# Transformer layer with conditioned norms: all engine programs in another order, the middle loops written out

## The diff under test

The function `schedule` and each engine's `part` are gone. Each engine has one flat list instead; the hardware loops over groups become Python loops, so that each group is emitted with constants. The order differs on every engine, in the head, in the middle groups and in the tail. The transposed second norm of sequence 1 (`turn_x2`) goes to another bank than that of sequence 0, and its wait for `h2_lo_done` is dropped. The load of the norm weights has a semaphore of its own, for which the first conditioning product no longer waits. The matmuls without use are pairs of 256 columns in f16 on a tile of their own.

```diff
-        def schedule(engine, part):
-
-
-            part(1, 0, None, True)
-            with engine.Fori(2, G - 1) as g:
-                part(g, g - 1, g - 2, True)
-            part(G - 1, G - 2, G - 3, False)
-            part(None, G - 1, G - 2, False)
...
+        def x2_bank(t):
+
+            return mlp_ps[:, 2 if second(t) else 3, 0]
...
-            with sp.Fori(2, G) as g:
+            for g in range(2, G):
                 sp.wait_ge(ld_xT, 16 * g - 16)
                 sp.wait_ge(ld_x, 16 * g - 16)
                 load_group(g)
-            with sp.Fori(0, G - 1) as g:
+            for g in range(0, G - 1):
...
-            act.dma_start(lnw_sb[:], ln_w).then_inc(ld_cond, 16)
+            act.dma_start(lnw_sb[:], ln_w).then_inc(ld_lnw, 16)
...
+            def warm_pair():
+
+                for half in range(2):
+                    nc.tensor.matmul(mlp_bank[1][:, half * TOK:(half + 1) * TOK], warm[:, 0:P], warm[:], start=True, stop=True)
+
             def keep_warm(n):
 
                 for _ in range(n):
-                    nc.tensor.matmul(mlp_bank[1], wqkv_hi[:, 0, 0:P],
-                                     wqkv_hi[:].rearrange("p c n -> p (c n)")[:, 0:2 * TOK], start=True, stop=True)
+                    warm_pair()
...
-                    wait(pe, h2_lo_done, t)
                 if pairs is not None:
                     wait(pe, m_done, pairs)
                 for c in range(C):
-                    mm = nc.tensor.transpose(mlp_ps[:, 3, 0, c * S:(c + 1) * S], x2n[:, s, c * P:(c + 1) * P], ident_sb[:])
+                    mm = nc.tensor.transpose(x2_bank(t)[:, c * S:(c + 1) * S], x2n[:, s, c * P:(c + 1) * P], ident_sb[:])
...
-                pe.wait_ge(*((ld_tw2, 16) if n else (ld_cond, 48)))
+                pe.wait_ge(*((ld_tw2, 16) if n else (ld_cond, 32)))
...
             turn_context(1, True)
             project_out(1, True)
             turn_qk(2)
+            keep_warm(4)
+            scores(2)
             turn_x2(0, 0, None)
-            keep_warm(2)
-            scores(2)
             project_qkv(3, 1)
-            keep_warm(2)
             turn_x2(1, 1, None)
-            schedule(pe, part)
+            keep_warm(4)
+            turn_probs(2, 0)
+            mlp_piece(0, 0, True)
+            mlp_piece(0, 1, True)
+            turn_probs(2, 1)
+            mlp_piece(0, 2, True)
+            context(2, 0)
+            mlp_piece(0, 3, True)
+            context(2, 1)
+            mlp_piece(0, 4, True)
+            turn_qk(3)
...
+            for g in range(2, G - 1):
+                turn_probs(2 * g, 0)
+                mlp_piece(g - 2, 20, True)
+                turn_probs(2 * g, 1)
+                turn_x2(2 * g - 1, 1, NPAIR * (g - 2 + 1))
+                mlp_piece(g - 2, 21, True)
+                mlp_piece(g - 2, 22, True)
+                mlp_piece(g - 2, 23, True)
+                context(2 * g, 0)
+                mlp_piece(g - 1, 0, True)
+                turn_qk(2 * g + 1)
+                context(2 * g, 1)
+                mlp_piece(g - 1, 1, True)
+                mlp_piece(g - 1, 2, True)
+                mlp_piece(g - 1, 3, True)
+                turn_context(2 * g, True)
+                scores(2 * g + 1)
+                mlp_piece(g - 1, 4, True)
+                mlp_piece(g - 1, 5, True)
+                project_out(2 * g, True)
+                project_qkv(2 * g + 2, 0)
+                turn_probs(2 * g + 1, 0)
+                mlp_piece(g - 1, 6, True)
+                mlp_piece(g - 1, 7, True)
+                turn_probs(2 * g + 1, 1)
+                mlp_piece(g - 1, 8, True)
+                mlp_piece(g - 1, 9, True)
+                mlp_piece(g - 1, 10, True)
+                mlp_piece(g - 1, 11, True)
+                context(2 * g + 1, 0)
+                turn_x2(2 * g, 0, NPAIR * (g - 1) + 2)
+                mlp_piece(g - 1, 12, True)
+                turn_qk(2 * g + 2)
+                context(2 * g + 1, 1)
+                mlp_piece(g - 1, 13, True)
+                mlp_piece(g - 1, 14, True)
+                turn_context(2 * g + 1, True)
+                scores(2 * g + 2)
+                mlp_piece(g - 1, 15, True)
+                mlp_piece(g - 1, 16, True)
+                project_out(2 * g + 1, True)
+                mlp_piece(g - 1, 17, True)
+                project_qkv(2 * g + 3, 1)
+                mlp_piece(g - 1, 18, True)
+                mlp_piece(g - 1, 19, True)
...
+            for g in range(2, G - 1):
+                p_low(2 * g, 0)
+                norm2_low(2 * g - 1)
+                finish(g - 2, 0)
+                p_low(2 * g, 1)
+                context_sums(2 * g, 0)
+                norm1_low(2 * g + 2, 0)
+                finish(g - 2, 1)
+                context_sums(2 * g, 1)
+                normalise(2 * g, 0)
+                normalise(2 * g, 1)
+                row_max(2 * g + 1, 0)
+                c_low(2 * g)
+                row_max(2 * g + 1, 1)
+                residual(2 * g)
+                norm1_low(2 * g + 3, 1)
+                silu(g - 1, 0)
+                gated(g - 1, 0)
+                p_low(2 * g + 1, 0)
+                rope(2 * g + 2, 0)
+                norm2(2 * g, 0)
+                silu(g - 1, 1)
+                gated(g - 1, 1)
+                p_low(2 * g + 1, 1)
+                norm2_low(2 * g)
+                context_sums(2 * g + 1, 0)
+                context_sums(2 * g + 1, 1)
+                normalise(2 * g + 1, 0)
+                normalise(2 * g + 1, 1)
+                silu(g - 1, 2)
+                gated(g - 1, 2)
+                row_max(2 * g + 2, 0)
+                c_low(2 * g + 1)
+                silu(g - 1, 3)
+                residual(2 * g + 1)
+                row_max(2 * g + 2, 1)
+                gated(g - 1, 3)
+                norm2(2 * g + 1, 1)
+                rope(2 * g + 3, 1)
...
+                tanh_of_pair(g - 1, 0)
+                c_high(2 * g)
+                norm1_high(2 * g + 3, 1, g + 1)
+                exps(2 * g + 1, 0)
+                exps(2 * g + 1, 1)
+                p_high(2 * g + 1, 0)
+                square2(2 * g, 0)
+                qkv_out(2 * g + 2, 0)
+                tanh_of_pair(g - 1, 1)
+                p_high(2 * g + 1, 1)
+                qk_high(2 * g + 2)
+                high_of_pair(g - 1, 0)
...
             residual(0)
+            weight_high(W_VECTOR[3:4])
             c_low(1)
             residual(1)
             norm2(0, 0)
-            norm1_low(3, 1)
+            norm1_low(4, 0)
+            row_max(2, 0)
             norm2(1, 1)
-            row_max(2, 0)
+            norm2_low(0)
             row_max(2, 1)
-            norm2_low(0)
+            norm2_low(1)
             rope(3, 1)
-            norm2_low(1)
-            schedule(dve, part)
+            p_low(2, 0)
```

More of the change, by code:

```diff
@@ L349, in weight_low @@
                     nc.gpsimd.tensor_tensor(lo, wide, hi.bitcast(F32), ALU.subtract).then_inc(w_lo_pool, 1)
[L351 to L378, removed]
             def o_weight_low():
@@ L401, in _ @@
+            rstd2_of(0, 0)
+            rstd2_of(1, 1)
             split_v(2)
             weight_low(range(3, 4))
-            qk_low(2)
+            rstd1_of(4, 0)
             weight_low(range(4, 5))
-            rstd2_of(0, 0)
-            rstd2_of(1, 1)
-            rstd1_of(3, 1)
+            rope_sum(3)
             weight_low(range(5, 6))
+            qk_low(3)
             weight_low(range(6, 7))
-            rope_sum(3)
             weight_low(range(7, 8))
-            schedule(pool, part)
+            weight_low(range(8, 9))
@@ new lines, in _ @@
+            split_v(3)
+            rstd1_of(5, 1)
+            weight_low(range(9, 10))
+            rope_sum(4)
+            rstd2_of(2, 0)
+            qk_low(4)
+            low_of_pair(0, 0)
+            low_of_pair(0, 1)
+            weight_low(range(10, 11))
+            low_of_pair(0, 2)
+            split_v(4)
+            weight_low(range(11, 12))
+            rstd2_of(3, 1)
+            low_of_pair(0, 3)
+            rope_sum(5)
+            for g in range(2, G - 1):
+                qk_low(2 * g + 1)
+                rstd1_of(2 * g + 2, 0)
+                split_v(2 * g + 1)
+                rstd2_of(2 * g, 0)
+                rope_sum(2 * g + 2)
+                qk_low(2 * g + 2)
+                low_of_pair(g - 1, 0)
+                split_v(2 * g + 2)
+                low_of_pair(g - 1, 1)
+                low_of_pair(g - 1, 2)
+                rstd1_of(2 * g + 3, 1)
+                rstd2_of(2 * g + 1, 1)
+                low_of_pair(g - 1, 3)
+                rope_sum(2 * g + 3)
@@ L415, in _ @@
+            qk_low(15)
+            split_v(15)
+            low_of_pair(6, 0)
+            rstd2_of(14, 0)
+            low_of_pair(6, 1)
+            low_of_pair(6, 2)
+            rstd2_of(15, 1)
+            low_of_pair(6, 3)
+            low_of_pair(7, 0)
+            low_of_pair(7, 1)
+            low_of_pair(7, 2)
         @block.scalar
@@ L517, in high_of_pair @@
```

(341 more changed lines are left out.)

133 lines of the change are left out of this document (46 added, 87 removed).

## The program it belongs to

```python
# x: 16 x 128 x 256, 8 query heads of width 32 on one key/value head, inner width 1024
def ada_rms(x, t, w, tw):
    n = x * jax.lax.rsqrt(jnp.mean(jnp.square(x), axis=-1, keepdims=True) + EPS)
    scale = t @ tw.T
    return n * (w * (1.0 + scale))[:, None, :]
...
res = x
h = ada_rms(x, time_emb, ln1_w, ln1_tw)
q, k, v = h @ Wq.T, h @ Wk.T, h @ Wv.T      # split in heads
q, k = apply_rope(q, pos_ids), apply_rope(k, pos_ids)
scores = einsum('bkgsd,bktd->bkgst', q, k) / sqrt(HD)
ctx = einsum('bkgst,bktd->bkgsd', softmax(scores), v)
x = res + ctx @ Wo.T
res = x
h = ada_rms(x, time_emb, ln2_w, ln2_tw)
return res + jax.nn.silu(h @ Wg.T) * (h @ Wu.T) @ Wd.T
```

## The kernel as it stood

| what | value |
|---|---|
| median of 3 runs | 256.02 us (254.08 to 256.75) |
| profiled execution, own time | 253.96 us |
| its span, first to last instruction | 252.2 us |
| TensorE matmul busy | 234.6 us (93%), 2203 matmuls |
| DVE, ACT, POOL busy | 186.8, 171.0, 116.0 us |
| chain that ended last, by engine | PE 59%, ACT 17%, DVE 12%, issue 9%, DMA 2% |
| TensorE busy in 210 to 220 us (straight code after the loop) | 10.00 of 10 us |
| mean granted TensorE clock | 0.980 of full speed |

### One profiled run, no edit

The page is one execution under the profiler, slowest core; times in us unless marked ns, Lnnn a source line. Parts: engine busy times, 40 slices in busy tenths (PEclk is TensorE's granted clock), DMA queues, the critical chain, the costliest instruction groups (busy, mean ns, idle before and its releaser), DMA issues.

```text
span 252.2 us, 6895 instructions
## 1 busy us (share of the span) xinstructions
PE 234.6 (93%) x2203; PEld 217.3 (86%) x2203; DVE 186.8 (74%) x468; ACT 171.0 (68%) x471; POOL 116.0 (46%) x208
## 2 busy tenths in 40 slices
PE   6887776999799999999999999999999999999995
PEld 2665555999799998999999999999899999998995
DVE  6588877578977778778786888778877877675352
ACT  4789778876677768676957776776867695652231
POOL 0455976149661647146434536163714651243240
PEclk9799995899999999999999999999999999999999
DMA  6894442000001000100010000000010001000101
GB/s 188 291 406 145 122 132 83 0 3 1 3 1 44 0 3 1 42 0 0 0 42 0 0 0 27 14 0 0 0 42 0 0 0 45 0 3 0 42 3 42
DMA packets 6400, 10.86 MB, mean 43 GB/s; under 512 B 1136, under 2 KB 2032, under 8 KB 6256
## 3 DMA queue, kind: packets, MB, share of 16 engines
q1 hardware_dynamic: 5952, 10.32, 11.6%
q10 hardware_dynamic: 432, 0.34, 0.6%
HBM read 8.55 MB, written 2.10 MB: 42 GB/s over the span
## 4 chain that ended last, share of the span: by engine, by line
PE 59%; ACT 17%; DVE 12%; issue 9%; DMA 2%; ACTq 1%; DVEq 0%
PE mlp_ps L659 13%; PE mlp_ps L661 12%; PE mlp_ps L660 12%; ACT probs L472 7%; PE half_ps L729 5%; DVE raw_max L965 3%; PE half_ps L720 2%; DVE h_lo L929 2%; DVE minus_max L968 2%; PE half_ps L738 2%; PE mlp_ps L774 2%; DMA lnw_sb<-in_ln_w_dram 2%; ACT m_hi L517 2%; ACT wgu_sb L512 1%; ACT q_st L466 1%
## 5 line engine op out<-in xcount | busy, mean ns | idle before, releaser
L659 PE MATMUL mlp_ps<-h_hi,wgu_hi 128*128 (+1 forms) x256 | 76.3, 298 | 0.0
L660 PE MATMUL mlp_ps<-h_lo,wgu_hi 128*128 (+1 forms) x256 | 72.3, 282 | 0.0
L661 PE MATMUL mlp_ps<-h_hi,wgu_lo 128*128 (+1 forms) x256 | 72.2, 282 | 0.0
L472 ACT ACTIVATE probs<-half_ps,minus_max,unscale 128x128 f32<-128x128 f32 x120 | 45.2, 466 | 21.9 <-DVE minus_max L968 21.9
L339 POOL TENSOR_TENSOR m_lo<-wgu_sb,m_hi 128x512 fp32r<-128x512 f32 x31 | 40.0, 1289 | 42.7 <-ACT m_hi L517 42.7
L659 PEld LDWEIGHTS mlp_ps<-h_hi,wgu_hi 128*128 128x128 f32 x256 | 48.4, 189 | 1.4
L660 PEld LDWEIGHTS mlp_ps<-h_lo,wgu_hi 128*128 128x128 f32 x256 | 48.6, 190 | 0.0
L661 PEld LDWEIGHTS mlp_ps<-h_hi,wgu_lo 128*128 128x128 f32 x256 | 48.5, 189 | 0.0
L1034 DVE SCALAR_TENSOR_TENSOR wgu_sb<-wgu_sb,mlp_ps 128x512 f32<-128x512 f32 x32 | 22.0, 687 | 34.5 <-ACT wgu_sb L512 34.5
L659 PE MATMUL mlp_ps<-wd_hi,m_hi 128*128 128x256 f32 x128 | 38.0, 297 | 0.0
L660 PE MATMUL mlp_ps<-wd_lo,m_hi 128*128 128x256 f32 x128 | 35.9, 281 | 0.0
(11 more groups left out here) (154 smaller groups left out, 541.5 us busy)
## 6 DMA issues: line engine op xcount, KB each, us to landing
wgu_sb<-in_wgu_dram SPq DMA_DIRECT2D x2, 1024.0 KB, 7.3
xT_sb<-in_xT_dram SPq DMA_DIRECT2D x7, 256.0 KB, 3.0
x_sb<-in_x_dram SPq DMA_DIRECT2D x7, 256.0 KB, 3.1
out_dram<-x_sb SPq DMA_DIRECT2D x7, 256.0 KB, 2.0
wd_sb<-in_wd_dram SPq DMA_DIRECT2D x1, 1024.0 KB, 10.5
tw_sb<-in_tw_dram SPq DMA_DIRECT2D x2, 256.0 KB, 3.6
wqkv_sb<-in_wqkv_dram ACTq DMA_DIRECT2D x1, 320.0 KB, 3.5
x_sb<-in_x_dram SPq DMA_DIRECT2D x2, 128.0 KB, 3.4
```

What stands on the lines that cost most here:

```text
L472: e = nc.scalar.activation(probs[:, h], head_bank(t, i)[:, (h % HH) * S:(h % HH + 1) * S], ACT.Exp, bias=minus_max[:, h:h + 1], scale=unsc ...
L659: nc.tensor.matmul(out_ap, a_hi, b_hi, start=first, stop=False)
L660: nc.tensor.matmul(out_ap, a_hi, b_lo, start=False, stop=False)
L661: return nc.tensor.matmul(out_ap, a_lo, b_hi, start=False, stop=last)
```

## Expected

TensorE was taken to bound the kernel once the MLP runs. Gains of 2.4 + 0.8 + 1.7 + 1.0 = 5.9 us, with about 0.5 more and perhaps 1.2 less, gave 5.2 us: 250.8 us, range 246.5 to 255.0.

## Timing with the edit

Run time went down by 3.9%.

The changed kernel takes 245.54 us (median of 4 runs, 244.94 to 246.22), beside 255.84 us before (254.08 to 256.75): a ratio of 0.9606, with a 95% interval of 0.9548 to 0.9664. That is 10.3 us faster, and under the lower end of the range. The profiled execution took 245.66 us, with a span of 243.8 us.

The account below looks back on a forecast made before the run.

Parts of the forecast that it names:

- 0.5 us forecast: Middle groups: a gain of about 0.5 us, added to the sum of 5.9 us.
- the cap on what constants and order could win behind the head: Loop: with the same useful matmuls, at most about 0.3 us in each of five iterations, 1.5 us in all.
- the wait of 2.4 us for the shared bank: Ahead of the loop: TensorE's wait for the second norm's low part, from two sequences sharing one bank, goes: 2.4 us.
- the allowance for new waits: Reordered head: perhaps 1.2 us of new waits, taken off the gain.
- 0.8 us for the norm weights: Ahead of the loop: most of the first conditioning product's 0.9 us wait for the norm weights goes: 0.8 us.
- 1.0 us for 60 to 70 us: In 60 to 70 us TensorE idled 1.4 us while DVE was busy; finer steps should save about 1 us.
- The term of the clock: Behind the 2.4 us wait: TensorE's clock, 0.73 for 10 us, no longer falls; 1.5 to 2 us back, 1.7 summed.
- the straight code behind the loop was already as dense: Behind the loop: the straight code was held as dense as the loop; the gain was placed ahead of the loop.
- The feared loss: Softmax becomes the limit: 1.5 us wait in each of six groups, no head gain, 265 us; unlikely (over 1% slower: 0.09).

## Afterwards

### Why the prediction was wrong

The forecast was 250.8 us (246.5 to 255.0), a gain of 5.2 us; measured were 245.54 us, a gain of 10.3 us. The direction, and that most of the gain lies ahead of the middle groups, came true. Of some 5 us missed, 1.9 lie in the head (4.7 us forecast, 6.6 measured) and 3.3 behind it (0.5 us forecast, 3.8 measured). The largest failure is the cap on what constants and order could win behind the head.

**The main cause is that MLP pieces now fill TensorE's waits for the softmax of sequence 2; the second cause is the written-out loops.** With the new head and the old loop and tail the kernel took 249.35 us, so the head is worth 6.6 us of the 10.3. When in the changed kernel only five MLP pieces were moved back behind the attention of sequence 2, on TensorE alone, it took 252.23 us, 6.7 us more. So this one placement is enough to lose the head's gain; whether it would win that much in the old head was not run. What it fills is a wait of 2.0 us for the exponentials and two shorter ones for the low part of the probabilities. The clock has a share: without the placement the granted clock was 0.50 of full speed (1.2 of 2.4 GHz) from 45 to 50 us, after TensorE had been busy for 1.91 us of the 5 us before; with it the clock was 1.00 there. Moving the pieces back also delays the next scores, and the shares were not measured apart. With the new order throughout, writing the loops out is worth 3.3 us more (248.86 us with hardware loops, 245.54 without).

**The step that took the wait of 2.4 us for the shared bank at its face value failed.** The forecast put 2.4 us on the second bank. With that bank alone the kernel before took 255.9 us, a ratio of 0.9991 (0.9941 to 1.0041): nothing that shows, and by the interval at most 1.5 us. TensorE then waited 3.5 us from 36 to 50 us, where it had waited 3.3 us, and all of it for the softmax of the next sequence; the clock in 40 to 50 us was 0.68. In the kernel before, the next steps on TensorE's list waited for the softmax in any case, and no work that was ready stood ahead of them. That the head's sum came out near (4.7 us forecast after the allowance for new waits, 6.6 measured) is luck: its largest term was worth nothing by itself, and filling the softmax waits was not in it. The terms of 0.8 us for the norm weights and of 1.0 us for 60 to 70 us were not run by themselves.

**The term of the clock was read from one execution.** The forecast gave back 1.5 to 2 us from the profiled execution's 10 us at a mean of 0.73. Three kernels with the same old head, the one before, the one with a wait of its loop taken away and the one with its loops written out, took 14.20, 13.34 and 15.55 us from the first transposes of sequence 2's probabilities to the first of sequence 3's, with a granted clock of 0.73, 1.00 and 0.66 in 40 to 50 us. So the clock fell in some executions of the same head and not in others. Beside the one at full clock, the execution that the forecast read took 0.9 us longer there and the third 2.2 us. If the clock makes up these differences, which is an estimate, the term of 1.7 us was too large for the first and too small for the other; its size is not fixed by one trace.

**The cap on the middle groups failed.** The forecast said that new order and constants could win at most 0.3 us in each of five groups, 1.5 us in all, as the only wait there showed 0.26 us idle. Measured: 0.5 us a group by the trace. Two readings were wrong. First, the idle time understates the wait. In the kernel before, both halves' transposes ran once without a wait, and once the second half, at 150.79 us, had to wait:

```profile
110.17 1.04 PE L729 MATMUL half_ps<-ident_sb,probs 128*128 128x128 f32 x8
...
149.92 0.60 PE L729 MATMUL half_ps<-ident_sb,probs 128*128 128x128 f32 x4
```

The second half started 0.87 us behind the first (149.92 to 150.79) in place of 0.44 (1.04 less 0.60), so 0.43 us of issue time were lost, because idle time is counted from the modelled end of a pipelined matmul. The Trainium skill, in "Perfetto Trace Analysis", section "Identifying the Most-Contended Engine", says that the busy share of matmuls is no good measure of how near TensorE is to its limit because they are pipelined; the trace agrees at this wait, with 0.26 us idle for 0.43 us lost.

Second, the wait was the end of a chain, and the constants, which the forecast put under the same cap as the order, shorten what TensorE waits for. When the wait alone was taken out of the old order, the time stayed (0.9997, interval 0.9961 to 1.0034) and a wait for VectorE took its place. The new order with its loops in hardware took 248.86 us, so that the written-out loops are worth 3.3 us in it; in the old order writing them out gave 2.05 us, of which 0.9 us lie in the middle groups. In the loop TensorE loses time at two places a group where it waits for VectorE, 0.6 us together. Ahead of these places VectorE starts on the low part of the second norm 0.16 and 0.25 us later behind ScalarE's high part than with constants. In the middle groups the new order by itself won nothing: 27.31 us a group with hardware loops, against 27.18 in the old order.

**That the straight code behind the loop was already as dense failed too.** TensorE's 10.00 busy us in 210 to 220 us showed no gap, yet from the transposes of sequence 14 to the last matmul the new order takes 43.61 us and the old 44.97, each behind hardware loops and the same new head; some 0.2 us of the difference is a transpose that only moved ahead of that point. By medians the new order of loop and tail together is worth 0.5 us, which is within the spread of the runs.

The Trainium skill, in "Runtime: NRT & Kernel Launch", section "Instruction fetch mechanics", names another price of loops, a stall for instructions when a taken branch leaves what is at hand. No such stall shows on TensorE at the loop's edge here: the matmuls around it start as far apart as in written-out code, within 0.02 us, and TensorE's losses lie inside the body. On the other engines such a stall is not ruled out: of VectorE's two delays, that of 0.25 us lies at the second step of its loop body and that of 0.16 us in the middle. Which engine's constants carry the 3.3 us was not tried; that VectorE's do is read from the trace only.

**The feared loss did not come.** The rival, 265 us if the transposes so near behind the scores had to wait, did not occur: they start 3.68 us after the scores without a wait, and only the half that is ready is asked for.

The sum by medians: 6.6 us for the head, 3.3 us for constants, 0.5 us for the new order of loop and tail, together 10.4 us against 10.3 measured. As each is the difference of two neighbouring medians, that they add up confirms nothing by itself.

### What to carry to other kernels

A wait is worth what stands behind it: ask what the engine's list holds next, and price an edit by the first instruction that could run earlier, not by the wait's length; taking ready work out from between the steps of a dependent chain cost 6.7 us here, while removing a single wait, in two separate runs, changed nothing that showed. Read lost time on TensorE from starts of matmuls, since 0.26 us of idle time stood for 0.43 us lost. Give a hardware loop a price of its own even where no row shows one: here it cost 0.63 us a group in one order (27.31 against 26.68) and 0.18 in another.

### What the runs showed of the hardware

The column of the granted clock read 1.00 in the first 10 us of the changed kernel's trace, while matmuls of 256 columns started 0.21 us apart there and 0.12 us apart in the same form at 16 us:

```profile
1.17 4.02 PE L724 MATMUL mlp_ps<-warm 128*128 128x256 f16 x18 [1.17 <-DVE warm L1289]
...
9.16 1.87 PE L724 MATMUL mlp_ps<-warm 128*128 128x256 f16 x8
...
16.02 1.04 PE L724 MATMUL mlp_ps<-warm 128*128 128x256 f16 x8
```

(4.02 less one 0.4 over 17 steps is 0.21, and 1.87 less 0.4 over 7 steps as well; 1.04 less one 0.2 over 7 steps is 0.12.) Matmuls of the same width in f32 started 0.21 us apart at 46 us of the kernel with five MLP pieces moved back, where the column read 0.50, and 0.12 us apart at 40 us of the changed kernel, where it read 1.00. By the spacing, then, these matmuls of the first 10 us ran at the lower of the two levels, though the column did not show it.
